# An attention and graph-attention layer pair on one core: copies, additions and value products in another order

## The chip, the cores and the metric

The kernel runs on 1 core of one Trainium2 chip. The metric is the device time of one execution in microseconds (us); a comparison of this kernel's times can tell about 0.2% apart. PE is the matmul engine TensorE, DVE is VectorE, ACT is ScalarE, POOL is GpSimd, SP is the engine that issues the transfers. SBUF is the memory the engines share, PSUM holds PE's results in eight banks.

## What is computed

Sixteen graphs of 512 nodes with 384 features each pass two layers. `x` is (16, 512, 384), `adj` is (16, 512, 512), boolean.

```python
h = jnp.maximum(_layernorm(x, axis=-1), 0.0)
x = x + _L0_gnn_ref(h, ..., adj)
h = jnp.maximum(_layernorm(x, axis=-1), 0.0)
x = x + _L1_gnn_ref(h, adj, ...)

# _L0: 6 heads of 64
scores = jnp.einsum('bhqd,bhkd->bhqk', q, k) / np.sqrt(HEAD_SIZE)
bias = jnp.where(graph_mask, 0.0, NEG)[:, None]
probs = jax.nn.softmax(scores + bias, axis=-1)
ctx = jnp.einsum('bhqk,bhkd->bhqd', probs, v)
return ctx @ Wf + bf

# _L1: 12 heads of 32
attn = attn_src + jnp.swapaxes(attn_dst, 2, 3)
attn = jnp.where(attn >= 0, attn, LEAKY_ALPHA * attn)
attn = jax.nn.softmax(jnp.where(mask, jnp.float32(-999.0), attn), axis=-1)
feat_out = jax.nn.elu(jnp.einsum('banm,bame->bane', attn, h) + b)
gate = jax.nn.sigmoid(feat_in @ H_w.T + H_b)
return gate * feat_out + (1.0 - gate) * feat_in
```

## The kernel before

One graph is a batch `b`; its 512 nodes are four tiles `t` of 128. The code writes out, for every engine, the order of its instructions by hand; semaphores join them, and each engine works strictly in its own order. One turn of the loop over batches is `layer2(b)` and then `attention(b + 1)`: the second layer of one batch is joined to the first layer of the next, whose queries, values and first scores are made while the second layer's aggregation runs.

Six banks are shared in a fixed rotation: `work0`, `work1` (numbers 0 and 1) and `score0` to `score3` (2 to 5). `HOME` says in which bank each product lands, and `LAYER2` and `attention_order()` in which order the users of a bank follow each other; a product may be written when the user before it has been drained (`bank_free`).

The first layer's heads go in three pairs `p`, two heads `i` at a time. For a pair and a tile, PE makes the scores (L1156), DVE adds the mask and takes the maxima (`maxima`, L822, two instructions), ACT takes the exps (`exps`, L576, two), DVE inverts the sums (`inverse`, L828), POOL scales the probabilities (`normalise`, L416, two). When a pair's four tiles are scaled, PE turns them in four steps c = 0 to 3 (`turn_probs`, L1173, 16 transposes of 64x64), one half into bank work0, the other into work1. `pT_copy` takes them out: DVE's (L832) empties work0, ACT's (L582) work1. The next step's turn needs both. `context` (L1190) multiplies with the values `v_tok`. Between these go the norms of the next batch (`turned_high` on ACT, L550, `turned_low` on DVE, L799), its keys (`query_key`, `qk_hi_copy` L557, `qk_low` L807) and the context's split (`ctx_high` L588, `ctx_low` L838).

The end of the batch before is done beside the attention, tile by tile: `positive` (DVE, L886), `elu` (ACT, L601), `difference` (DVE, L891), `add_out` (POOL, L458 and L460), then the store. These are the operations that `if fin:` guards.

In `layer2` the gate products come first (`gate_product`, bank 0 or 1), then `spread` (L1233) and the aggregation in `STEPS` = 12 steps n: DVE's `edges` (L867, three), ACT's `last_maxima` (L614, L617) with POOL's `last_edge` (L450), PE's `aggregate` (L1252, L1258). The value products of the next batch are `values` on PE (L1099, 9 instructions) and `value` on ACT (L562). The tail follows the last step: `turn_sums` (L1271, L1272) turns the sums of one tile into a bank, `inverse_den` (L873) and `divide` (L878) on DVE take them out, between the scores, maxima, exps and scalings of the next batch's pair 0.

## Time and profile before

| | us |
|---|---|
| median of 3 runs | 1788.58 |
| lowest and highest run | 1787.78, 1788.93 |
| the profiled execution | 1789.52 |
| its span | 1787.7 |
| PE busy | 1669.8 (93%) |
| DVE busy | 1331.6 (74%) |
| ACT busy | 1102.6 (62%) |
| POOL busy | 1035.6 (58%) |

The profile is of one execution. The span is counted from its first instruction to its last. Rows of a timeline give the start and the duration, then the line and what is written and read; an idle time in brackets is that of the engine just before the row, with who ended it. The times in rows count from the start of the span; the rows below are taken around one batch in the middle of the program, since all batches but the first and the last look alike.

### The profile page before, as it was taken

Reading aid. Unit: us, or ns where it says so; the run is one execution under the profiler, and the core shown is the slowest. Engines: PE = TensorE matmul, PEld = TensorE weight load, DVE = VectorE, ACT = ScalarE, POOL = GpSimd, SP = SyncE. Lnnn points to the kernel's source line nnn. Section 1 sums busy time; section 2 is a strip of 40 time slices with the busy share of each in tenths; the row PEclk is TensorE's granted clock in tenths of the full one; section 3 lists DMA queues with packets and bytes.
Section 4 is the critical chain, followed back from the end, with each engine's and each line's share of the span. In section 5 each row is a group of like instructions: output and inputs, shape, how many; then the busy total and the mean of one; then the engine's idle time right before and its main releaser. Section 6 shows DMA issues by size and latency. Waiting matters only on the chain.

```text
span 1787.7 us, 34621 instructions
## 1 busy us (share of the span) xinstructions
PE 1669.8 (93%) x12528; PEld 1021.7 (57%) x12528; DVE 1331.6 (74%) x3130; ACT 1102.6 (62%) x2231; POOL 1035.6 (58%) x1287
## 2 busy tenths in 40 slices
PE   6899999999999999999999999999999999999885
PEld 4474655647465574655657465574655746556462
DVE  4778687786878768677786877768777786876856
ACT  2666566675666656566665666666566665666653
POOL 4356565674656656565564646646575565655735
PEclk9899999999999999999999999999999999999997
DMA  4000101001010010100001010010100101000000
GB/s 156 19 19 11 50 7 37 19 16 45 7 54 7 15 40 8 54 7 25 30 12 50 7 37 25 11 44 7 54 7 15 41 12 50 7 19 19 10 10 18
DMA packets 38248, 48.24 MB, mean 27 GB/s; under 512 B 2624, under 2 KB 38080, under 8 KB 38080
## 3 DMA queue, kind: packets, MB, share of 16 engines
q1 hardware_dynamic: 38080, 46.03, 8.0%
q8 instruction: 102, 1.67, 0.4%
q14 instruction: 66, 0.54, 0.1%
HBM read 33.44 MB, written 12.58 MB: 26 GB/s over the span
## 4 chain that ended last, share of the span: by engine, by line
PE 74%; DVE 12%; ACT 6%; issue 3%; POOL 2%; DMA 0%; SPq 0%; DVEq 0%; POOLq 0%
PE work L1099 16%; PE score L1099 16%; PE acc L1258 8%; PE acc L1190 6%; PE acc L1252 6%; PE score L1156 6%; ACT arena L576 5%; PE work L1173 5%; DVE arena L867 4%; DVE sm L822 3%; PE work L1252 3%; POOL arena L416 2%; PE acc L1211 2%; PE score L1233 2%; PE score L1114 1%
## 5 line engine op out<-in xcount | busy, mean ns | idle before, releaser
L867 DVE SCALAR_TENSOR_TENSOR arena<-score,uqT,adjT 128x512 f32<-128x512 f32 x576 | 389.2, 745 | 33.3 <-PE score L1233 22.7
L416 POOL TENSOR_SCALAR arena<-arena,rinv 128x512 f32<-128x512 f32 x384 | 280.3, 746 | 186.1 <-DVE rinv L828 186.1
L576 ACT ACTIVATE arena<-sm,nmax 128x512 f32<-128x512 f32 x384 | 273.3, 714 | 126.2 <-DVE nmax L822 124.9
L450 POOL TENSOR_TENSOR arena<-arena,adjT 128x512 f32<-128x512 f32 x192 | 223.9, 1166 | 122.6 <-ACT arena L617 118.3
L822 DVE CUSTOM_DVE_ANT_0 sm<-score,mask 128x512 f32<-128x512 f32 x384 | 247.6, 685 | 56.8 <-issue 30.2
L1173 PEld LDWEIGHTS work<-ident_f,arena 64*128 64x128 f32 x3072 | 114.8, 140 | 180.8 <-issue 180.8
L1258 PE MATMUL acc<-arena,u_den 128*3 128x512 f32 x1536 | 200.8, 592 | 0.0
L1190 PE MATMUL acc<-arena,v_tok 128*64 128x512 f32 x768 | 197.7, 614 | 0.0
L423 POOL TENSOR_TENSOR rstd<-var,mhalf 128x1 f32<-128x1 f32 x128 | 68.7, 549 | 218.2 <-DVE var L786 218.2
L614 ACT ACTIVATE arena<-score,nqT 128x512 f32<-128x512 f32 x192 | 129.9, 677 | 100.8 <-PE score L1233 73.3
L1173 PE MATMUL work<-ident_f,arena 64*128 64x64 f32 x3072 | 138.0, 229 | 55.3 <-ACT arena L582 34.2
L832 DVE COPY arena<-work 128x512 f32<-128x512 f32 x192 | 130.9, 682 | 63.8 <-PE work L1173 63.7
L582 ACT ACTIVATE arena<-work 128x512 f32<-128x512 f32 x192 | 112.7, 587 | 94.0 <-PE work L1173 92.5
L1252 PE MATMUL acc<-arena 128*32 128x512 f32 x1024 | 135.2, 599 | 11.4 <-DVE arena L867 9.5
L617 ACT ACTIVATE arena<-arena,uqT 128x512 f32<-128x512 f32 x192 | 138.8, 723 | 6.2
L458 POOL TENSOR_TENSOR fin_g<-arena 128x384 f32<-128x384 f32 x64 | 69.1, 1080 | 114.1 <-DVE arena L891 113.7
L1258 PEld LDWEIGHTS acc<-arena,u_den 128*3 128x3 f32 x1536 | 42.4, 86 | 117.8 <-issue 117.8
L443 POOL TENSOR_TENSOR arena<-arena,uqT 128x384 f32<-128x384 f32 x64 | 61.3, 957 | 80.8 <-DVE uqT L1016 80.8
L1156 PE MATMUL score<-qk_hi 64*128 64x512 f32 x384 | 95.0, 481 | 5.2 <-DVE nmax L822 3.8
L544 ACT ACTIVATE hn<-xres,shift,rstd 128x384 f32<-128x384 f32 x64 | 45.4, 710 | 78.4 <-DVE shift L791 77.0
L807 DVE SCALAR_TENSOR_TENSOR qk_lo<-score,bias_c,qk_hi 128x512 fp32r<-128x512 f32 x64 | 47.9, 749 | 51.5 <-ACT qk_hi L557 51.5
L799 DVE SCALAR_TENSOR_TENSOR hT_lo<-score,hT_hi 128x384 fp32r<-128x384 f32 x112 | 59.0, 552 | 30.3 <-ACT hT_hi L550 30.2
(168 smaller groups left out, 3954.5 us busy)
## 6 DMA issues: line engine op xcount, KB each, us to landing
x_in<-in_x SPq DMA_DIRECT2D x16, 768.0 KB, 4.8
xb<-in_x SPq DMA_DIRECT2D x16, 768.0 KB, 4.6
out_x<-xres SPq DMA_DIRECT2D x64, 192.0 KB, 1.9
adj_u<-in_adj SPq DMA_DIRECT2D x16, 256.0 KB, 2.8
arena<-in_wk SPq DMA_DIRECT2D x1, 576.0 KB, 6.2
arena<-in_wq SPq DMA_DIRECT2D x1, 576.0 KB, 7.2
arena<-in_wv SPq DMA_DIRECT2D x1, 576.0 KB, 8.6
arena<-in_wf SPq DMA_DIRECT2D x1, 576.0 KB, 9.6
```

What stands on the lines that cost most here:

```text
L416: nc.gpsimd.tensor_scalar(pr, pr, rinv[:, p, t, i:i + 1], 1.0, ALU.mult, ALU.mult).then_inc(probs_ready, 1)
L450: nc.gpsimd.tensor_tensor(edge_at(n, HG - 1), t_ring[:, n % 2], adjT[:, n % TT], ALU.mult).then_inc(last_edge_ready, 1)
L576: nc.scalar.activation(probs[p % 2 * 2 + i][:, t], sm[:, n % NSM], ACT.Exp, scale=-1.0, bias=nmax[:, p, t, i:i + 1], accum_out=rsum[:, p, ...
L617: nc.scalar.activation(t_ring[:, n % 2], t_ring[:, n % 2], ACT.Identity, bias=uqT[:, c, DROW + h:DROW + h + 1]).then_inc(max_ready, 1)
L822: mark_drained(nc.vector.tensor_tensor_reduce(sm[:, n % NSM], bank_of(g, "s", p, t, i)[:], mask[:, t], 1.0, 3.0e38, ALU.add, ALU.min, nmax ...
L867: nc.vector.scalar_tensor_tensor(out=edge_at(n, j), in0=score[j][:], scalar=uqT[:, c, q:q + 1], in1=adjT[:, c], op0=ALU.max, op1=ALU.mult) ...
L1099: ins = nc.tensor.matmul(ps, l(c), r(c), start=(c == 0 and i == 0), stop=(c == FC - 1 and i == 2))
L1156: ins = nc.tensor.matmul(bank_of(g, "s", p, t, i)[:], l[rows, 0, p, q], r[rows, 1, p], start=(n == 0), stop=(n == len(terms) - 1))
L1173: ins = nc.tensor.transpose(bank_of(b, "turn", p, c, half)[:, at:at + DH0], probs[p % 2 * 2 + i][rows, t, c * P:(c + 1) * P], ident_f[rows ...
L1190: ins = nc.tensor.matmul(acc[p % 2][i * DH0:(i + 1) * DH0], v_tok[:, c, f:f + DH0], pT[c % 2][:, i], start=(c == 0), stop=(c == TT - 1))
L1252: ins = nc.tensor.matmul(num[j * DH1:(j + 1) * DH1], h_tok[:, c, f:f + DH1], edge_at(n, j), start=(c == 0), stop=(c == TT - 1), skip_group ...
L1258: ins = nc.tensor.matmul(acc[1][j * DH1:j * DH1 + NG], u_den[:, c, g, j], edge_at(n, j), start=(n == 0), stop=(n == STEPS - 1), skip_group ...
```

## The change

Six things change their place; no instruction is added or taken away.
- On ACT the copies of turned steps stand between the exps of single tiles, no longer behind those of two.
- On POOL the scalings of the third pair are done one after the other, and the last additions of tiles 1 to 3 come behind them.
- On DVE the positive parts and differences of tiles 1 to 3 come later, and some copies of turned steps earlier.
- The value product of tile 0 is made ahead of the first aggregation step and that of tile 1 in the place of the former one; the tanh of three gate tiles stands behind the maxima of steps 2, 3 and 6.
- In the tail, the score of tile 3 comes earlier, and the divide of tile 1 behind the maxima of tile 3.
- The first turn of each pair waits for the scaled tiles one by one.

```diff
--- before.py
+++ after.py
@@ -31,6 +31,8 @@
 ROWS = DROW + NH1
 NSM = 4
 
+TANH_AT = {2: 1, 3: 2, 6: 3}
+
 SPREADS = (3, 0, 1, 2)
 
 
@@ -40,7 +42,7 @@
 
 HOME = {
     ("k", 0): 2, ("k", 1): 3, ("k", 2): 5, ("q", 0): 1, ("q", 1): 4, ("q", 2): 1,
-    ("v", 0): 1, ("v", 1): 1, ("v", 2): 1, ("v", 3): 0,
+    ("v", 0): 0, ("v", 1): 1, ("v", 2): 1, ("v", 3): 0,
     ("out", 0): 3, ("out", 1): 4, ("out", 2): 5, ("out", 3): 0,
     ("adj", 0): 1, ("adj", 1): 2, ("adj", 2): 3, ("adj", 3): 4,
     ("norm2", 0): 5, ("norm2", 1): 0, ("norm2", 2): 2, ("norm2", 3): 3,
@@ -88,9 +90,9 @@
 LAYER2 = ([("out", t) for t in range(TT)] + [("adj", c) for c in range(TT)]
           + [("norm2", 0), ("norm2", 1), ("q", 0), ("norm2", 2), ("norm2", 3), ("q", 1),
              ("feat", 0), ("feat", 1), ("feat", 2), ("tok", 0), ("tok", 1), ("tok", 2), ("tok", 3),
-             ("gate", 0), ("gate", 1), ("uq", 0), ("gate", 2), ("gate", 3), ("q", 2), ("num", 1), ("v", 0)]
-          + both("s", 0, 0) + both("s", 0, 1) + [("v", 1), ("fin", 0)] + both("s", 0, 2) + [("v", 2), ("fin", 1)]
-          + both("s", 0, 3) + [("fin", 2), ("v", 3), ("fin", 3)] + both("s", 1, 0))
+             ("gate", 0), ("gate", 1), ("uq", 0), ("gate", 2), ("gate", 3), ("v", 0), ("q", 2), ("num", 1), ("v", 1)]
+          + both("s", 0, 0) + both("s", 0, 1) + [("fin", 0)] + both("s", 0, 2) + [("v", 2)] + both("s", 0, 3)
+          + [("fin", 1), ("fin", 2), ("v", 3), ("fin", 3)] + both("s", 1, 0))
 START_UP = ([("norm1", t) for t in range(TT)]
             + [("k", 0), ("q", 0), ("k", 1), ("q", 1), ("k", 2), ("q", 2), ("v", 0), ("v", 1), ("v", 2), ("v", 3)]
             + [x for t in range(TT) for x in both("s", 0, t)] + both("s", 1, 0))
@@ -464,14 +466,11 @@
                     normalise(g, 1, t)
                 if fin:
                     add_out(g - 1, 0)
-                normalise(g, 2, 0)
-                if fin:
-                    add_out(g - 1, 1)
-                for t in range(1, TT):
+                for t in range(TT):
                     normalise(g, 2, t)
                 if fin:
-                    add_out(g - 1, 2)
-                    add_out(g - 1, 3)
+                    for t in range(1, TT):
+                        add_out(g - 1, t)
 
             def add_bias(g):
                 pool.wait_ge(res_loaded, 16 * g + 16)
@@ -627,40 +626,39 @@
             def attention(g, more, fin):
                 pT_copy(g, 0, 0)
                 exps(g, 1, 1)
+                pT_copy(g, 0, 1)
                 exps(g, 1, 2)
-                pT_copy(g, 0, 1)
+                pT_copy(g, 0, 2)
                 exps(g, 1, 3)
                 if fin:
                     elu(g - 1, 0)
-                pT_copy(g, 0, 2)
+                pT_copy(g, 0, 3)
                 if more:
                     turned_high(g + 1, 0, 0)
                     turned_high(g + 1, 0, 1)
-                pT_copy(g, 0, 3)
                 exps(g, 2, 0)
+
+                pT_copy(g, 1, 0)
+                exps(g, 2, 1)
+                ctx_high(g, 0)
+                pT_copy(g, 1, 1)
+                exps(g, 2, 2)
+                pT_copy(g, 1, 2)
+                if more:
+                    turned_high(g + 1, 0, 2)
+                    turned_high(g + 1, 0, 3)
+                exps(g, 2, 3)
+                pT_copy(g, 1, 3)
                 if fin:
                     elu(g - 1, 1)
-                exps(g, 2, 1)
-
-                pT_copy(g, 1, 0)
-                ctx_high(g, 0)
-                exps(g, 2, 2)
-                pT_copy(g, 1, 1)
-                exps(g, 2, 3)
-                if fin:
                     elu(g - 1, 2)
-                pT_copy(g, 1, 2)
-                if more:
-                    turned_high(g + 1, 0, 2)
-                    turned_high(g + 1, 0, 3)
-                pT_copy(g, 1, 3)
+
+                pT_copy(g, 2, 0)
+                ctx_high(g, 1)
+                if more:
+                    qk_hi_copy(g + 1, 0, "k")
                 if fin:
                     elu(g - 1, 3)
-
-                pT_copy(g, 2, 0)
-                ctx_high(g, 1)
-                if more:
-                    qk_hi_copy(g + 1, 0, "k")
                 pT_copy(g, 2, 1)
                 if more:
                     qk_hi_copy(g + 1, 1, "k")
@@ -714,19 +712,20 @@
 
                 for n in range(STEPS):
                     last_maxima(b, n)
-                    if n < 3:
-                        tanh_gate(b, n + 1)
+                    if more and n == 1:
+                        value(b + 1, 0)
+                    if n in TANH_AT:
+                        tanh_gate(b, TANH_AT[n])
                     if more and n == 4:
                         qk_hi_copy(b + 1, 2, "q")
                     if n % TT == 1 and n > 1:
                         sums_copy(b, n // TT - 1)
                     if more and n == 8:
-                        value(b + 1, 0)
+                        value(b + 1, 1)
                 if more:
                     exps(b + 1, 0, 0)
                 sums_copy(b, NG - 1)
                 if more:
-                    value(b + 1, 1)
                     exps(b + 1, 0, 1)
                     value(b + 1, 2)
                     exps(b + 1, 0, 2)
@@ -905,58 +904,55 @@
                 pT_copy(g, 0, 1)
                 inverse(g, 1, 1)
                 maxima(g, 1, 3)
+                pT_copy(g, 0, 2)
+                inverse(g, 1, 2)
                 if fin:
                     dve.wait_ge(gate_ready, g * TT)
                     dve.wait_ge(h2p_ready, g * TT)
                     positive(g - 1, 0)
-                pT_copy(g, 0, 2)
-                inverse(g, 1, 2)
+                pT_copy(g, 0, 3)
+                inverse(g, 1, 3)
                 if fin:
                     difference(g - 1, 0)
-                inverse(g, 1, 3)
                 if more:
                     turned_low(g + 1, 0, 0)
                     turned_low(g + 1, 0, 1)
-                pT_copy(g, 0, 3)
                 maxima(g, 2, 0)
-                if fin:
-                    positive(g - 1, 1)
                 maxima(g, 2, 1)
 
                 pT_copy(g, 1, 0)
                 inverse(g, 2, 0)
-                if fin:
-                    difference(g - 1, 1)
                 maxima(g, 2, 2)
                 inverse(g, 2, 1)
                 pT_copy(g, 1, 1)
                 ctx_low(g, 0)
                 maxima(g, 2, 3)
                 inverse(g, 2, 2)
+                pT_copy(g, 1, 2)
+                if fin:
+                    positive(g - 1, 1)
+                if more:
+                    turned_low(g + 1, 0, 2)
+                    turned_low(g + 1, 0, 3)
+                pT_copy(g, 1, 3)
+                inverse(g, 2, 3)
                 if fin:
                     positive(g - 1, 2)
-                pT_copy(g, 1, 2)
-                inverse(g, 2, 3)
+                    difference(g - 1, 1)
+
+                pT_copy(g, 2, 0)
                 if fin:
                     difference(g - 1, 2)
-                if more:
-                    turned_low(g + 1, 0, 2)
-                pT_copy(g, 1, 3)
-                if more:
-                    turned_low(g + 1, 0, 3)
-                if fin:
                     positive(g - 1, 3)
-
-                pT_copy(g, 2, 0)
                 if more:
                     qk_low(g + 1, 0, "k")
                 pT_copy(g, 2, 1)
                 ctx_low(g, 1)
+                if fin:
+                    difference(g - 1, 3)
                 if more:
                     qk_low(g + 1, 1, "k")
                 pT_copy(g, 2, 2)
-                if fin:
-                    difference(g - 1, 3)
                 pT_copy(g, 2, 3)
                 ctx_low(g, 2)
                 if more:
@@ -1031,13 +1027,24 @@
                     maxima(b + 1, 0, 0)
                 dve.wait_ge(agg_done, (b + 1) * STEPS)
                 nc.vector.tensor_copy(denT, acc[1][:]).then_inc(den_drained, 1)
-                for t in range(TT):
-                    if more and t < TT - 1:
-                        maxima(b + 1, 0, t + 1)
-                    if more:
-                        inverse(b + 1, 0, t)
-                    inverse_den(b, t)
-                    divide(b, t)
+                if more:
+                    maxima(b + 1, 0, 1)
+                    inverse(b + 1, 0, 0)
+                inverse_den(b, 0)
+                divide(b, 0)
+                if more:
+                    maxima(b + 1, 0, 2)
+                    inverse(b + 1, 0, 1)
+                    maxima(b + 1, 0, 3)
+                    inverse(b + 1, 0, 2)
+                inverse_den(b, 1)
+                divide(b, 1)
+                inverse_den(b, 2)
+                divide(b, 2)
+                if more:
+                    inverse(b + 1, 0, 3)
+                inverse_den(b, 3)
+                divide(b, 3)
                 if more:
                     maxima(b + 1, 1, 0)
 
@@ -1162,11 +1169,10 @@
 
                 for half in range(2):
                     bank_free(pe, b, "turn", p, c, half)
-                if c == 0:
-                    pe.wait_ge(probs_ready, b * NS + tile_no(p, TT - 1, 1) + 1)
-                settle(pe)
                 for i in range(2):
                     for t in range(TT):
+                        if c == 0:
+                            pe.wait_ge(probs_ready, b * NS + tile_no(p, t, i) + 1)
                         for half in range(2):
                             rows = slice(half * DH0, (half + 1) * DH0)
                             at = (i * TT + t) * DH0
@@ -1329,6 +1335,8 @@
                 for j in SPREADS:
                     spread(b, 0, j)
                 gate_product(b, 3)
+                if more:
+                    values(b + 1, 0)
 
                 for n in range(STEPS):
                     if more and n == STEPS - 1:
@@ -1337,21 +1345,19 @@
                     if more and n == 1:
                         query_key(b + 1, 2, "q")
                     if more and n == 5:
-                        values(b + 1, 0)
+                        values(b + 1, 1)
                     if n in (1, 5):
 
                         for j in SPREADS:
                             spread(b, n // TT + 1, j)
                 if more:
                     scores(b + 1, 0, 1)
-                    values(b + 1, 1)
                 turn_sums(b, 0)
                 if more:
                     scores(b + 1, 0, 2)
                     values(b + 1, 2)
+                    scores(b + 1, 0, 3)
                 turn_sums(b, 1)
-                if more:
-                    scores(b + 1, 0, 3)
                 turn_sums(b, 2)
                 if more:
                     values(b + 1, 3)
```

ACT's order at the start of a batch's attention, first before. L576 is a pair of exps, L582 the copy of a turned step, L601 the elu, L550 the next batch's norms:

```order
L582 ACTIVATE arena<-work1 128x8x64
L576 ACTIVATE arena,rsum<-sm,nmax 128x512 x4
L582 ACTIVATE arena<-work1 128x8x64
L576 ACTIVATE arena,rsum<-sm,nmax 128x512 x2
L601 ACTIVATE arena<-arena 128x384
L582 ACTIVATE arena<-work1 128x8x64
L550 ACTIVATE hT1_hi<-score0 128x3x128
L550 ACTIVATE hT1_hi<-score1 128x3x128
L582 ACTIVATE arena<-work1 128x8x64
```

and now, with L575 for L576, L581 for L582, L600 for L601, L549 for L550:

```order
L581 ACTIVATE arena<-work1 128x8x64
L575 ACTIVATE arena,rsum<-sm,nmax 128x512 x2
L581 ACTIVATE arena<-work1 128x8x64
L575 ACTIVATE arena,rsum<-sm,nmax 128x512 x2
L581 ACTIVATE arena<-work1 128x8x64
L575 ACTIVATE arena,rsum<-sm,nmax 128x512 x2
L600 ACTIVATE arena<-arena 128x384
L581 ACTIVATE arena<-work1 128x8x64
L549 ACTIVATE hT1_hi<-score0 128x3x128
L549 ACTIVATE hT1_hi<-score1 128x3x128
```

The copy of the second step has moved from behind two pairs of exps (x4) to behind one (x2), and each copy after it likewise.

DVE's order in the tail, before, from the divide of the second tile on. L873 and L878 are the reciprocal and the divide of one finished tile, L822 the maxima, L828 the reciprocal of the exps' sums:

```order
L873 RECIPROCAL rden<-work0 128x12
L878 TENSOR_TENSOR arena<-work0,rden 128x384
L822 ISA sm,nmax<-score2,mask 128x512
L822 ISA nmax 128x1
L822 ISA sm,nmax<-score3,mask 128x512
L822 ISA nmax 128x1
L828 RECIPROCAL rinv<-rsum 128x2
L873 RECIPROCAL rden<-work1 128x12
L878 TENSOR_TENSOR arena<-work1,rden 128x384
L828 RECIPROCAL rinv<-rsum 128x2
L873 RECIPROCAL rden<-work1 128x12
L878 TENSOR_TENSOR arena<-work1,rden 128x384
```

and now (L872 and L877, L821, L827):

```order
L821 ISA sm,nmax<-score2,mask 128x512
L821 ISA nmax 128x1
L821 ISA sm,nmax<-score3,mask 128x512
L821 ISA nmax 128x1
L827 RECIPROCAL rinv<-rsum 128x2
L872 RECIPROCAL rden<-work0 128x12
L877 TENSOR_TENSOR arena<-work0,rden 128x384
L872 RECIPROCAL rden<-work1 128x12
L877 TENSOR_TENSOR arena<-work1,rden 128x384
```

The divide out of bank work0 has moved behind the two maxima and the reciprocal of the last tile of pair 0.

DVE's order in the third pair, before, from its first copy on. L832 is the copy of a turned step, L807 and L838 low halves, L891 a difference:

```order
L832 COPY arena<-work0 128x8x64
L807 SCALAR_TENSOR_TENSOR qk_lo<-score0,bias_c,qk_hi 128x512
L832 COPY arena<-work0 128x8x64
L838 SCALAR_TENSOR_TENSOR qk_lo<-acc1,bias_c,qk_hi 128x512
L807 SCALAR_TENSOR_TENSOR qk_lo<-score1,bias_c,qk_hi 128x512
L832 COPY arena<-work0 128x8x64
L891 SCALAR_TENSOR_TENSOR arena<-arena 128x384
L832 COPY arena<-work0 128x8x64
```

and now (L831, L806, L837, L890; L885 is a positive part):

```order
L827 RECIPROCAL rinv<-rsum 128x2
L885 SCALAR_TENSOR_TENSOR arena<-arena,hn 128x384
L890 SCALAR_TENSOR_TENSOR arena<-arena 128x384
L831 COPY arena<-work0 128x8x64
L890 SCALAR_TENSOR_TENSOR arena<-arena 128x384
L885 SCALAR_TENSOR_TENSOR arena<-arena,hn 128x384
L806 SCALAR_TENSOR_TENSOR qk_lo<-score0,bias_c,qk_hi 128x512
L831 COPY arena<-work0 128x8x64
L837 SCALAR_TENSOR_TENSOR qk_lo<-acc1,bias_c,qk_hi 128x512
L890 SCALAR_TENSOR_TENSOR arena<-arena 128x384
L806 SCALAR_TENSOR_TENSOR qk_lo<-score1,bias_c,qk_hi 128x512
L831 COPY arena<-work0 128x8x64 x2
```

Two positive parts and a difference stand ahead of the first copy, a difference and a positive part behind it, and the difference that stood behind the third copy has moved ahead of it.

## Rows read from the trace of the kernel before

**Rows 1.** Chain that ended last, in order of time: start, duration, what.

```profile
812.20 0.72 PE work L1173 x16
...
869.77 1.46 PE score L1219 x12
...
883.72 2.29 PE work L1099 x9
...
886.93 0.99 PE acc L1252 x8
...
887.93 0.86 PE acc L1258 x8
...
893.94 1.78 PE work L1099 x9
...
908.27 0.91 PE score L1156 x6
...
1018.96 0.33 PE work L1271 x3
```

**Rows 2.** PE's timeline, 862 to 966 us.

```profile
879.74 1.07 PE L1252 MATMUL acc<-arena 128*32 128x512 f32 x8 [0.59 <-DVE arena L867]
...
917.79 0.55 PE L1271 MATMUL work<-ident_f,arena 128*128 128x128 f32 x3 [0.21 <-DVE arena L878]
...
920.16 0.72 PE L1173 MATMUL work<-ident_f,arena 64*128 64x64 f32 x16 [0.81 <-POOL arena L416]
...
922.40 0.72 PE L1173 MATMUL work<-ident_f,arena 64*128 64x64 f32 x16
...
926.05 0.72 PE L1173 MATMUL work<-ident_f,arena 64*128 64x64 f32 x16 [0.81 <-ACT arena L582]
...
935.08 0.71 PE L1173 MATMUL work<-ident_f,arena 64*128 64x64 f32 x16 [1.02 <-ACT arena L582]
...
951.65 0.71 PE L1173 MATMUL work<-ident_f,arena 64*128 64x64 f32 x16
```

**Rows 3.** DVE's timeline, 896 to 966 us.

```profile
915.63 0.69 DVE L822 CUSTOM_DVE_ANT_0 sm<-score,mask 128x512 f32<-128x512 f32 x1 [0.25 <-PE score L1156]
...
916.93 0.21 DVE L873 RECIPROCAL rden<-work 128x12 f32<-128x12 f32 x1
...
919.57 0.69 DVE L822 CUSTOM_DVE_ANT_0 sm<-score,mask 128x512 f32<-128x512 f32 x1 [0.26 <-PE score L1156]
...
933.48 0.68 DVE L832 COPY arena<-work 128x512 f32<-128x512 f32 x1
...
941.16 0.68 DVE L832 COPY arena<-work 128x512 f32<-128x512 f32 x1
...
945.96 0.69 DVE L832 COPY arena<-work 128x512 f32<-128x512 f32 x1 [2.99 <-PE work L1173]
...
948.90 0.69 DVE L832 COPY arena<-work 128x512 f32<-128x512 f32 x1 [0.36 <-PE work L1173]
...
950.82 0.68 DVE L832 COPY arena<-work 128x512 f32<-128x512 f32 x1
```

**Rows 4.** ACT's timeline, 866 to 936 us.

```profile
886.28 0.69 ACT L614 ACTIVATE arena<-score,nqT 128x512 f32<-128x512 f32 x1 [2.65 <-PE score L1233]
...
908.76 0.58 ACT L625 ACTIVATE arena<-acc 128x512 f32<-128x512 f32 x1
...
920.30 0.72 ACT L576 ACTIVATE arena<-sm,nmax 128x512 f32<-128x512 f32 x1 [2.05 <-DVE nmax L822]
...
925.38 0.57 ACT L582 ACTIVATE arena<-work 128x512 f32<-128x512 f32 x1
```

**Rows 5.** Lines L886 and L891: duration ns min/median/max, first and last start, forms.

```profile
L886 DVE SCALAR_TENSOR_TENSOR arena<-arena,hn x64: 549/759/1343, 170.3 to 1777.4; 128x384 f32<-128x384 f32 x64
...
L891 DVE SCALAR_TENSOR_TENSOR arena<-arena x64: 528/557/1353, 171.9 to 1779.9; 128x384 f32<-128x384 f32 x64
```

**Rows 6.** POOL's timeline, 896 to 966 us.

```profile
952.04 1.00 POOL L458 TENSOR_TENSOR fin_g<-arena 128x384 f32<-128x384 f32 x1 [7.12 <-DVE arena L891]
```

More of the change, by code:

```diff
@@ L638, in attention @@
                     turned_high(g + 1, 0, 1)
-                pT_copy(g, 0, 3)
                 exps(g, 2, 0)
-                if fin:
-                    elu(g - 1, 1)
+                pT_copy(g, 1, 0)
                 exps(g, 2, 1)
-                pT_copy(g, 1, 0)
                 ctx_high(g, 0)
+                pT_copy(g, 1, 1)
                 exps(g, 2, 2)
-                pT_copy(g, 1, 1)
-                exps(g, 2, 3)
-                if fin:
-                    elu(g - 1, 2)
                 pT_copy(g, 1, 2)
@@ L655, in attention @@
                     turned_high(g + 1, 0, 3)
+                exps(g, 2, 3)
                 pT_copy(g, 1, 3)
                 if fin:
-                    elu(g - 1, 3)
+                    elu(g - 1, 1)
+                    elu(g - 1, 2)
                 pT_copy(g, 2, 0)
@@ L663, in attention @@
                     qk_hi_copy(g + 1, 0, "k")
+                if fin:
+                    elu(g - 1, 3)
                 pT_copy(g, 2, 1)
@@ L954, in attention @@
                 ctx_low(g, 1)
+                if fin:
+                    difference(g - 1, 3)
                 if more:
@@ L957, in attention @@
                 pT_copy(g, 2, 2)
-                if fin:
-                    difference(g - 1, 3)
                 pT_copy(g, 2, 3)
```

## The prediction

> **What bounds the kernel now.** I read the page first: by its busy times, in the table above, PE works for 93% of the span. The chain of waits gives the rhythm: the first turn of the first pair's probabilities, L1173 with 16 transposes, starts at 812.20 and again at 920.16, so a batch takes 107.96 us [rows 1, 2]. PE does the same instructions before and after the change, so only the moments in which PE stands can be won or lost. PE's timeline names them: 0.59 before the first aggregation step (879.74), 0.21 in the tail (917.79, for the divide), 0.81 before the first turn (920.16, for POOL's scaling), and 0.81 and 1.02 in the attention (926.05, 935.08, both for ScalarE's copy of half a turned step) [rows 2]. That is 3.4 us a batch. It is a ceiling: behind the last two VectorE runs with almost no gap from its maxima at 919.57 to its copy at 941.16 [rows 3], so a copy that ScalarE makes early soon meets a VectorE that is not earlier.
>
> Short names: T(p,c) is PE's turn of step c of pair p; its copies are the two halves that ScalarE and VectorE take out of the banks, which the next turn needs. A row's duration overlaps the next instruction's start by 0.08, and I count from start to start: 0.61 for one maximum, 0.6 for VectorE's copy, 0.66 for a low half of 512 columns (a copy and two of these are the 1.92 from 948.90 to 950.82), 0.48 for a difference, and 0.47 for a low half of as many columns [rows 3, 5].
>
> **Value product 0 moves ahead of the aggregation.** PE is free at 879.74 - 0.59 = 879.15, and its second aggregation step ends at 883.72. The product takes 1.78. A step behind other work takes 0.99 + 0.86 = 1.85, the next one 2 x 0.86 = 1.72; by 881.79 the awaited edges are there in any case. Now 879.15 + 1.78 + 1.85 + 1.72 = 884.5 [rows 1, 2]. PE pays 0.8 for 1.78, and everything to the end of the aggregation shifts by +0.8. Value product 1 takes the slot that product 0 had: nothing. ScalarE's copy of product 0 delays its own maxima by about 1, covered by the 2.65 that it idles before 886.28 [rows 4]; without that cover it would cost up to 1. The moved tanhs lie in the same idle.
>
> **The tail.** It starts at 908.27 + 0.8 = 909.05 and is one product shorter. Score 1 (0.91) ends at 909.96. Turning the sums needs ScalarE's copy of the last ones, which begins at 908.76 + 0.8 = 909.54; from the start of such a copy to PE's go are 926.05 - 925.38 = 0.67, so 910.21 [rows 1, 2, 4]. Then sums 0.59, score 0.9, product 1.79, score 0.9: the last score of pair 0 ends at 914.39, for 915.42 before (its maxima start 0.21 later, at 915.63). But product 3 goes into the bank of the second finished tile, and that tile's divide now stands behind the last maxima: 914.39 + 0.21 + 1.22 + 0.08 = 915.90, and from that pair's start to PE's go are 917.79 - 916.93 = 0.86 [rows 2, 3]. PE, done with the sums at 915.15, waits until 916.76: **a new stall of 1.6**. Product 3, sums and the first score of pair 1 end at 916.76 + 1.79 + 0.43 + 0.9 = 919.88, and T(0,0) starts at 919.9 for 920.16; POOL's last scaling, for which PE waited, hangs on a reciprocal that comes 0.4 earlier, and drops out. Gain here 0.25. But that score ended at 919.57 - 0.26 = 919.3 before. So VectorE's maxima of pair 1 begin 0.58 later, and ScalarE's exps, too: 920.88 for 920.30 [rows 3, 4].
>
> **The copies between exps.** T(0,1) follows the first exps by 922.40 - 920.30 = 2.10, so it comes at 922.98, 0.58 late. From there the order helps: ScalarE's next copy stands behind two exps and no longer four, and is done before PE arrives. T(0,2) follows T(0,1) by 926.05 - 922.40 = 3.65, 0.81 of it stall; now by 2.84: 925.8, a gain of 0.25, and T(0,3) keeps it at 928.3 [rows 2].
> VectorE now copies T(0,3) before the reciprocal, the difference and two low halves that stood ahead of it. That copy cannot start until the turn's 0.72 is over, at 929.0, and VectorE idles for some 0.9. Behind it come 0.6 + 0.08 + 0.48 + 0.94 and four maxima, 2.44: the copy of T(1,0) starts at 933.6, no earlier than 933.48, though a positive part has left that stretch. PE's go is 951.65 - 950.82 = 0.83 behind: T(1,1) at 934.4 for 935.08. To the copy of T(1,3) VectorE then has three copies 1.8, a low context 0.66, four maxima 2.44, three reciprocals 0.24, one positive part 0.76, low halves 0.94, together 6.84: 940.44 for 941.16. **Gain up to here 0.72** [rows 2, 3].
>
> **The third pair.** The displaced positive parts and differences run here. All but one lie in what VectorE idles before 945.96 (2.99) and cost nothing. Difference 3 (0.48) now stands between the copies of T(2,1) and T(2,2), where VectorE already was what PE waits for: 948.90 to 950.82, 1.92, and PE's T(2,3) at 951.65. Now 948.90 - 0.72 = 948.18, + 1.92 + 0.48 = 950.58, + 0.83 = 951.41 [rows 2, 3]. So **0.72 shrinks to 0.24**. Behind it PE is dense up to the next aggregation, and the 0.24 stays. POOL's last three additions, moved behind pair 2's scalings, end near 952, where the last one began at 952.04 before [rows 6]. The scalings are released at 941.1, behind the copy of T(1,3), and with two of some 0.75 are done near 942.9, before T(2,0) at 944.5: nothing; late by more than 1.6, they would hold it.
>
> **Waits inside the first turns.** The three turns with c = 0 now ask for each tile, 7 more waits each. No row shows such a wait between 64-column transposes. The nearest: L1219, 12 transposes with a wait at every third, takes 1.46; three of the sums' take 0.33: (1.46 - 4 x 0.33) / 4 = 0.035 a wait at most, so 0 to 21 x 0.035 = 0.7 us a batch [rows 1]. I take 0, since a first instruction behind other work (0.99 for 0.86) costs as much without a wait. A gain is excluded: in all three turns the last tile is there before PE comes.
>
> **Sum.** -0.25 us for 15 batches (the last one has no next): -3.8. The profiled execution took 1789.5 for its span of 1787.7 and is 0.9 over the median of the runs, 1788.58. From the median: 1784.8.
>
> **A rule against it.** Positive parts and differences have medians of 0.759 and 0.557 but reach 1.34 and 1.35 [rows 5]: something holds them at times, and POOL works beside them. The Trainium skill, SBUF — State Buffer, section "SBUF: two separate sides", says that a Vector operation with two SBUF inputs and a GpSimd operation that reads SBUF exclude each other, and that the later one blocks wholly. The trace has the long cases that this asks for; the new order puts these operations next to POOL's additions, and by the rule the time would be that of rival 2.
>
> **The rivals.**
> 1. VectorE is less tight than I count it (each step is a full duration, and the 0.9 idle may not arise), so that difference 3 finds room: 0.72 to 1.0 stay, 11 to 15 us, 1773.6 to 1777.6. Against it: between PE's own arrival at T(2,3) and its go lie only 0.2 now. Chance 0.17.
> 2. Slower: POOL's third addition starts by my times behind difference 2, at 946.3, and takes 2.1 to 2.2 with its two parts of 1.0 each [rows 6]: it ends at 948.5, only 0.9 ahead of difference 3. If it is later, difference 3 is held and takes up to 1.35 for 0.557 in the stretch that sets T(2,3): -0.24 + 0.8 = +0.55 a batch, +8: 1797. It decides from a delay of 0.9 on. Chance 0.13.
> 3. The waits cost their bound: -0.24 + 0.7 = +0.45 a batch, +7: 1795. Chance 0.08.
> 4. Nothing lasts: 0.8 paid in the aggregation, 0.58 at pair 1's entry and difference 3 eat it all: 1788 to 1789. Chance 0.14.
> My forecast, -0.6 to 0 a batch (1779.6 to 1788.6): 0.48.
>
> **How the numbers follow.** About 0.2% (3.6 us, 0.24 a batch) is what a measurement of this kernel can tell from no change, and my sum stands on that line. Of the 0.48 I put 0.28 beyond it, 0.19 within, 0.01 on the other side. Rival 1 is faster, rival 4 the same, rivals 2 and 3 slower but for 0.02. Faster 0.45, same 0.35, slower 0.20. The range reaches from rival 1's gain into rival 2's loss, 1774 to 1796.
>
> **What would show it.** Right: no idle before the first aggregation step, and that stretch's end 0.8 later; a new wait of PE in the tail for the divide, about 1.6; none for POOL at T(0,0); T(0,2) without a wait, T(1,1) with one for VectorE; T(2,3) with about 0.5 for VectorE's copy; a batch of 107.7. Wrong: T(2,3) without a wait (rival 1), L891 at 0.8 or more in the third pair (rival 2), first turns at 0.9 and more for 0.72 (rival 3). What would upset the sum most is the divide in the tail: a tenth there moves the entry of pair 1, and all behind it, by a tenth.

## The result: 0.6% slower

| | us |
|---|---|
| before, median of 6 runs | 1788.59 (1787.53 to 1789.78) |
| changed, median of 6 runs | 1796.53 (1793.63 to 1814.62) |
| ratio | 1.0057, 95% interval 1.0034 to 1.0079 |
| the profiled executions, span | 1787.7 and 1792.4 |

The forecast was 1784.8, range 1774 to 1796. The kernel got slower, by more than its runs are uncertain, and its median lies just outside the range. One of the six changed runs, 1814.62, had a mean granted clock of 0.941 where the others had 0.989 to 0.991. Six later runs of the same kernel took 1794.01 to 1795.95, ratio 1.0031 (1.0019 to 1.0043); their median, 1795.50, would lie just inside. The loss is therefore 0.3% to 0.6%, and the profiled execution (1794.22 for 1789.52) is on the low side of it.

The page first. PE's busy time is the same as before (1669.8), only the span is longer:

```profile
PE 1669.4 (93%) x12528; PEld 1017.6 (57%) x12528; DVE 1314.7 (73%) x3130; ACT 1102.2 (61%) x2231; POOL 1038.4 (58%) x1287
```

The list of waits of the changed kernel (engine, line, waited for whom: us in total, times, longest) names what PE waits for now. L1163 is a score product, L798 `turned_low`, L1106 a projection, L877 the divide, L1179 the turn, L831 VectorE's copy:

```profile
PE score L1163 <- DVE hT_lo L798: 23.6, 15, 1.6
PE work L1106 <- DVE arena L877: 20.7, 15, 1.7
PE work L1179 <- DVE arena L831: 8.4, 16, 0.8
```

The second and the third I had forecast, as 1.6 and 0.5 a batch; they are 1.4 (20.7 in 15) and 0.5. The first, 1.6 in each of 15 batches, I had not. In PE's timeline of one batch it is the row at 824.15:

```profile
769.76 1.16 PE L1239 MATMUL score<-r_rows,pick 128*128 128x512 f32 x4
774.02 1.07 PE L1258 MATMUL acc<-arena 128*32 128x512 f32 x8
...
809.97 0.44 PE L1106 MATMUL work<-wv_hi,hT_hi 128*128 128x384 f32 x1 [1.36 <-DVE arena L877]
...
813.22 0.71 PE L1179 MATMUL work<-ident_f,arena 64*128 64x64 f32 x16
...
816.25 0.68 PE L1179 MATMUL work<-ident_f,arena 64*128 64x64 f32 x15 [0.46 <-ACT arena L581]
...
818.65 0.71 PE L1179 MATMUL work<-ident_f,arena 64*128 64x64 f32 x16
...
821.11 0.72 PE L1179 MATMUL work<-ident_f,arena 64*128 64x64 f32 x16
...
824.15 0.51 PE L1163 MATMUL score<-qk_hi 64*128 64x512 f32 x2 [1.59 <-DVE hT_lo L798]
...
826.92 0.71 PE L1179 MATMUL work<-ident_f,arena 64*128 64x64 f32 x16
...
845.56 0.71 PE L1179 MATMUL work<-ident_f,arena 64*128 64x64 f32 x16 [0.50 <-DVE arena L831]
```

The stalls of [rows 2] are gone as forecast: none ahead of the aggregation (774.02), none for POOL at T(0,0) (813.22), none at T(0,2) (818.65) and none at T(1,1). In their place stand the divide, the later T(0,1), the score, and the copy at T(2,3). VectorE at the same place shows why the score waits:

```profile
820.26 0.86 DVE L885 SCALAR_TENSOR_TENSOR arena<-arena,hn 128x384 f32<-128x384 f32 x1
821.86 0.69 DVE L831 COPY arena<-work 128x512 f32<-128x512 f32 x1 [0.73 <-PE work L1179]
822.47 0.16 DVE L827 RECIPROCAL rinv<-rsum 128x2 f32<-128x2 f32 x1
822.54 0.54 DVE L890 SCALAR_TENSOR_TENSOR arena<-arena 128x384 f32<-128x384 f32 x1
822.99 1.01 DVE L798 SCALAR_TENSOR_TENSOR hT_lo<-score,hT_hi 128x384 fp32r<-128x384 f32 x2
...
825.29 0.69 DVE L821 CUSTOM_DVE_ANT_0 sm<-score,mask 128x512 f32<-128x512 f32 x1
...
827.67 0.69 DVE L831 COPY arena<-work 128x512 f32<-128x512 f32 x1 [1.07 <-PE work L1179]
```

`HOME` gives the norms of tiles 0 and 1 the banks score0 and score1, and the score of pair 2, tile 1 the same two. VectorE's low halves (822.99, until 824.0) are what empties them. They stand behind the copy at 821.86 now, which waits for the turn at 821.11; before, they were done ahead of it. PE is through with the score ahead by 822.6, waits for the low halves until 824.15, and T(1,0), which stands behind that score in its order, comes late too, and VectorE waits for it in turn (1.07).

To compare executions I use one measure: starts of PE's rows, counted from the first `spread` of the aggregation (876.41 before, 769.76 above), as the median over the batches 1 to 13 of the program, from the traces' records. A batch is the distance from one such start to the next.

| us behind the first spread | before | forecast | changed |
|---|---|---|---|
| second aggregation step | 5.39 | 6.4 | 6.01 |
| value product 3 | 39.38 | 40.35 | 40.21 |
| T(0,0) | 43.79 | 43.5 | 43.46 |
| T(0,1) | 46.03 | 46.57 | 46.49 |
| T(0,2) | 49.69 | 49.4 | 48.90 |
| second score of pair 2 (tile 1) | 53.47 | not given | 54.40 |
| T(1,0) | 56.23 | not given | 57.16 |
| T(1,1) | 58.70 | 58.0 | 58.69 |
| T(2,3) | 75.27 | 75.0 | 75.81 |
| the batch | 108.00 | 107.75 | 108.59 |

Up to T(0,2) the forecast holds, or names a later time than was measured. From T(0,2) to T(1,0) the changed kernel then takes 8.26 where the one before took 6.54.

### The profile page after: what moved, and what is told of

Same layout as the page of the kernel before. It is cut to its first block, busy times and chain, and to the rows that moved or that the text cites. A ratio compares the mean times of both kernels' runs of the same rounds, so it can differ in the third digit from the quotient of the medians.

```text
span 1792.4 us, 34573 instructions
## 1 busy us (share of the span) xinstructions
PE 1669.4 (93%) x12528; PEld 1017.6 (57%) x12528; DVE 1314.7 (73%) x3130; ACT 1102.2 (61%) x2231; POOL 1038.4 (58%) x1287
## 3 DMA queue, kind: packets, MB, share of 16 engines
q1 hardware_dynamic: 38080, 46.03, 8.0%
## 4 chain that ended last, share of the span: by engine, by line
PE 74%; DVE 14%; issue 6%; ACT 4%; POOL 1%; DMA 0%; SPq 0%; DVEq 0%; POOLq 0%
PE work L1106 19%; PE score L1106 16%; PE acc L1264 7%; PE acc L1196 6%; PE acc L1258 5%; PE work L1179 4%; PE score L1163 4%; DVE arena L831 4%; PE work L1258 3%; ACT arena L575 3%; DVE sm L821 3%; PE score L1239 2%; DVE arena L866 2%; DVE hT_lo L798 2%; PE acc L1217 2%
## 5 line engine op out<-in xcount | busy, mean ns | idle before, releaser
L575 ACT ACTIVATE arena<-sm,nmax 128x512 f32<-128x512 f32 x384 | 273.6, 716 | 122.1 <-DVE nmax L821 122.1
L821 DVE CUSTOM_DVE_ANT_0 sm<-score,mask 128x512 f32<-128x512 f32 x384 | 247.7, 686 | 62.1 <-issue 30.1
L831 DVE COPY arena<-work 128x512 f32<-128x512 f32 x192 | 131.2, 683 | 96.7 <-PE work L1179 96.6
L1179 PEld LDWEIGHTS work<-ident_f,arena 64*128 64x128 f32 x3072 | 113.8, 139 | 149.7 <-DVE arena L831 100.5
L581 ACT ACTIVATE arena<-work 128x512 f32<-128x512 f32 x192 | 113.9, 593 | 119.5 <-PE work L1179 118.5
L1179 PE MATMUL work<-ident_f,arena 64*128 64x64 f32 x3072 | 139.0, 229 | 25.2 <-DVE arena L831 8.4
L1163 PE MATMUL score<-qk_hi 64*128 64x512 f32 x384 | 95.9, 487 | 27.4 <-DVE hT_lo L798 23.6
L1106 PE MATMUL work<-wv_hi,hT_hi 128*128 128x384 f32 x192 | 69.9, 364 | 21.3 <-DVE arena L877 20.7
L1163 PEld LDWEIGHTS score<-qk_hi 64*128 64x128 f32 x384 | 39.2, 189 | 75.7 <-issue 43.9
```

The costliest lines, as they stand in the source:

```text
L575: nc.scalar.activation(probs[p % 2 * 2 + i][:, t], sm[:, n % NSM], ACT.Exp, scale=-1.0, bias=nmax[:, p, t, i:i + 1], accum_out=rsum[:, p, ...
L821: mark_drained(nc.vector.tensor_tensor_reduce(sm[:, n % NSM], bank_of(g, "s", p, t, i)[:], mask[:, t], 1.0, 3.0e38, ALU.add, ALU.min, nmax ...
L831: mark_drained(nc.vector.tensor_copy(pT_half[c % 2][:, :, 0], bank_of(b, "turn", p, c, 0).rearrange("p (a n) -> p a n", n=DH0)), b, "turn" ...
L1106: ins = nc.tensor.matmul(ps, l(c), r(c), start=(c == 0 and i == 0), stop=(c == FC - 1 and i == 2))
L1163: ins = nc.tensor.matmul(bank_of(g, "s", p, t, i)[:], l[rows, 0, p, q], r[rows, 1, p], start=(n == 0), stop=(n == len(terms) - 1))
L1179: ins = nc.tensor.transpose(bank_of(b, "turn", p, c, half)[:, at:at + DH0], probs[p % 2 * 2 + i][rows, t, c * P:(c + 1) * P], ident_f[rows ...
```

## The experiments

**The changed kernel with the norms first again, and the kernel before with the norms late.** Both edits move the same two pairs of calls across the copy of T(0,3), in opposite directions. They are not exact opposites on VectorE: in the kernel with the norms late, the reciprocal and difference 0 stay ahead of that copy.

```diff
 norms_first, from the changed kernel. ScalarE:
-                pT_copy(g, 0, 3)
                 if more:
                     turned_high(g + 1, 0, 0)
                     turned_high(g + 1, 0, 1)
+                pT_copy(g, 0, 3)
 VectorE:
+                if more:
+                    turned_low(g + 1, 0, 0)
+                    turned_low(g + 1, 0, 1)
                 pT_copy(g, 0, 3)
                 inverse(g, 1, 3)
                 if fin:
                     difference(g - 1, 0)
-                if more:
-                    turned_low(g + 1, 0, 0)
-                    turned_low(g + 1, 0, 1)
 norms_late, from the kernel before. ScalarE:
+                pT_copy(g, 0, 3)
                 if more:
                     turned_high(g + 1, 0, 0)
                     turned_high(g + 1, 0, 1)
-                pT_copy(g, 0, 3)
 VectorE:
+                pT_copy(g, 0, 3)
                 if more:
                     turned_low(g + 1, 0, 0)
                     turned_low(g + 1, 0, 1)
-                pT_copy(g, 0, 3)
```

> The changed kernel with one piece undone: ScalarE and VectorE take out the next batch's norm tiles 0 and 1 (turned_high, turned_low) ahead of the copy of T(0,3) again. Theory A (the second score of pair 2, tile 1, waits for the banks score0 and score1 that hold those norm tiles): the 0.93 us by which that score starts late after its neighbour (54.40 - 51.88 = 2.52 for 0.81 in the kernel before, behind the batch's first spread) goes away, T(1,0) starts at about 55.5 for 57.16 and T(2,3) at 75.0 to 75.3 for 75.81, a batch takes 107.8 to 108.1 for 108.59: 7 to 11 us faster than the changed kernel's 1796.5, 1785 to 1790. Rival B (the later entry of pair 1, T(0,1) at 46.49 for 46.03, is what costs the batch): the score's wait goes but T(2,3) stays at 75.6 to 75.8, 1793 to 1797.

> The kernel before with that piece alone: the norm tiles 0 and 1 are taken out behind the copy of T(0,3). Theory A: the second score of pair 2, tile 1 waits about 1 us, a batch takes 0.5 to 0.9 us more than 108.00, the time is 8 to 14 us over 1788.6. Rival B: nothing is lost, since VectorE has room there, within 2 us of before.

Norms first: 1784.05 us (1782.87 to 1785.24), ratio to before 0.9970 (0.9959 to 0.9982), just under the 1785 to 1790 that I expected; a batch 107.83. Norms late: 1811.94 us, ratio 1.0126 (1.0111 to 1.0141); a batch 109.52, 1.52 over before, for the 0.5 to 0.9 that I expected. PE's timeline, norms first and then norms late, at that score:

```profile
926.91 0.50 PE L1163 MATMUL score<-qk_hi 64*128 64x512 f32 x2 [0.86 <-DVE hT_lo L798]
```

```profile
943.70 0.50 PE L1156 MATMUL score<-qk_hi 64*128 64x512 f32 x2 [1.50 <-DVE hT_lo L799]
```

The one piece turns the change from 0.6% slower than before to 0.3% faster, and makes the old kernel slower by a wait of the same score for the same low halves. Theory A holds. Rival B falls as the cause of this wait: T(0,1) is at 46.50 in the kernel with the norms first too, and T(2,3) comes at 75.09, not at 75.6 or later. What the late entry costs beside it is measured further down, in tail_back. The wait has not gone wholly, 0.86 is left, because on ScalarE the norms stand behind two exps and an elu, and VectorE waits for them:

```profile
923.73 0.84 DVE L885 SCALAR_TENSOR_TENSOR arena<-arena,hn 128x384 f32<-128x384 f32 x1
925.74 1.02 DVE L798 SCALAR_TENSOR_TENSOR hT_lo<-score,hT_hi 128x384 fp32r<-128x384 f32 x2 [1.16 <-ACT hT_hi L549]
```

In the kernel with the norms late VectorE waits for ScalarE's norms as well, 0.35, behind a copy that itself waits for the turn:

```profile
941.49 0.69 DVE L832 COPY arena<-work 128x512 f32<-128x512 f32 x1 [0.81 <-PE work L1173]
942.53 1.02 DVE L799 SCALAR_TENSOR_TENSOR hT_lo<-score,hT_hi 128x384 fp32r<-128x384 f32 x2 [0.35 <-ACT hT_hi L550]
```

**The change in three parts,** each alone on the kernel before: the waits by tile (L1173's loop), the second layer (values, tanh, tail), the attention's orders (ScalarE, VectorE, POOL).

```diff
 waits by tile:
-                if c == 0:
-                    pe.wait_ge(probs_ready, b * NS + tile_no(p, TT - 1, 1) + 1)
-                settle(pe)
...
+                        if c == 0:
+                            pe.wait_ge(probs_ready, b * NS + tile_no(p, t, i) + 1)
```

The first edit also takes out `settle`, by which PE counts up a semaphore ahead of each of the twelve turns of a batch, and puts in 21 waits. So it is not so that nothing is added or taken away by the change; it is so for the instructions that work on data.

> The kernel before with only the waits inside the first turns (probabilities tile by tile). Theory: nothing in a steady batch (108.00), as the last tile is there before PE comes, except T(0,0), which can begin up to 0.7 before the last scaling is done and so up to 0.3 earlier; if that is kept, 2 to 4 us less in all. The wait's own bound would show as first turns longer than 0.49 from first to last start; I expect 0.49. Rival C: the waits are why the changed kernel's runs spread from 1793.6 to 1814.6, for 1787.5 to 1789.8 before: then this one spreads too.

> The kernel before with only the second layer's half of the change: value products moved, tanh moved, tail in another order. Theory A: the aggregation ends 0.6 later and T(0,0) 0.3 earlier as in the changed kernel, T(0,1) 0.46 later; then VectorE and ScalarE work in the old order, whose copies stand behind four exps, so the delay of 0.46 is carried: a batch 108.2 to 108.5, 3 to 7 us over before. Rival B (the tail is the whole loss): a batch 108.6, 8 to 9 us over. Gain of my first forecast: 107.8 or less, 3 us under.

> The kernel before with only the attention's half of the change: the orders of ScalarE, VectorE and POOL in the attention, without the second layer's moves and without the waits by tile. If the parts add up (0.59 a batch for all, 0.09 for the second layer's, -0.37 for the waits), it is worth +0.6 to +0.9 a batch, 1797 to 1803; if the waits gained only where POOL's scaling held T(0,0), which the changed kernel has not, it is +0.3 to +0.6, 1792 to 1797. The second score of pair 2, tile 1 waits about 1.7 in either case.

| alone on the kernel before | us | ratio | a batch |
|---|---|---|---|
| waits by tile | 1782.89 | 0.9965 (0.9952 to 0.9978) | 107.63 |
| second layer | 1789.28 | 1.0000 (0.9990 to 1.0010) | 108.09 |
| attention | 1798.08 | 1.0049 (1.0034 to 1.0064) | 108.53 |

The waits cost nothing, and on the kernel before they gain 0.37 a batch, more than the 2 to 4 us in all that I expected: T(0,0) starts at 43.05 for 43.79 and turns while POOL still scales the last tile. That `settle` is gone was not run apart from the waits; where no wait holds a turn nothing moved, T(2,2) follows T(2,1) by 1.65 with it and without. PE's row and POOL's, in that kernel:

```profile
916.26 0.82 PE L1172 MATMUL work<-ident_f,arena 64*128 64x64 f32 x16
```

```profile
914.06 2.69 POOL L416 TENSOR_SCALAR arena<-arena,rinv 128x512 f32<-128x512 f32 x4 [1.77 <-DVE rinv L828]
```

POOL is busy until 916.75, PE's turn began at 916.26 and lasts 0.82 for 0.72. T(0,1) is not earlier for it (46.09), but the scores between are, and T(0,2) is by 0.3. In a steady batch of the changed kernel this part gains little, since its T(0,0) waits for PE's own work: it starts at 43.46 with these waits and at 43.48 with the second layer's part alone, which lacks them. The second layer's part is worth nothing by itself. That is less of a loss than either theory expected: T(0,0) comes 0.31 earlier and T(0,1) 0.43 later, but T(0,2), which in the old order waits for ScalarE's copy anyway, only 0.07 later. The attention's orders are the loss, 0.53 a batch where the whole change costs 0.59, and the wait of the score stands in them (54.31). The three parts add up to 0.25 and not to 0.59, so the waits' 0.37 is not there in the whole, as the second alternative for attention_alone said (its time, 1798.08, is a little over the 1797 given there). The runs of none of the three spread as the changed kernel's first six did (rival C falls: 1782.43 to 1783.69 for the waits).

**Mending one term after the other.** Each starts from the kernel with the norms first.

```diff
 diff3_behind, VectorE, third pair:
-                if fin:
-                    difference(g - 1, 3)
                 if more:
                     qk_low(g + 1, 1, "k")
                 pT_copy(g, 2, 2)
+                if fin:
+                    difference(g - 1, 3)
 tail_back, PE (VectorE's tail as in the kernel before):
                     values(b + 1, 2)
-                    scores(b + 1, 0, 3)
                 turn_sums(b, 1)
+                if more:
+                    scores(b + 1, 0, 3)
 all_mended: both, and turned_high / turned_low of tiles 0 and 1 ahead of
 exps(g, 1, 3) on ScalarE and of positive(g - 1, 0) on VectorE.
```

> norms_first with difference 3 again behind the copy of T(2,2). Theory D (the difference stands in the stretch of VectorE that PE waits for): T(2,3) at 74.6 behind the first spread for 75.09, which is PE's own arrival (T(2,2) at 72.87 + 1.66 and a little); all of it stays, a batch 107.35 for 107.83, 7 us under norms_first: 1777. Rival (the wait only moves to the context or to the copy of T(2,3)): T(2,3) earlier, but a batch above 107.7, 1782 to 1784.

> norms_first with the tail's order of the kernel before (a divide after each pair of maxima, the second tile's sums turned ahead of the last score), but with the value products where the change put them. Theory E (the bank of the second finished tile makes PE stand 1.5 to 1.7 in the tail and brings pair 1's first scores late): no wait of PE for the divide, the score of pair 1 ends at 41.5 to 41.8 behind the first spread for 43.01, T(0,1) at 45.0 to 45.4 for 46.50; T(2,3) at 74.0 to 74.6 for 75.09, a batch 106.8 to 107.3, 1768 to 1776. Rival F (behind the entry VectorE and the exps set the pace and take it all back): T(0,1) early, T(2,3) at 75, 1782 to 1785. Rival G (POOL's scaling now makes T(0,0) wait and the entry gains nothing).

> norms_first with both of these edits, and with the two norm tiles taken out ahead of the exps of tile 3 (ScalarE) and of the positive part (VectorE). If each is worth what it is alone and the earlier norms take away the rest of the wait of the second score of pair 2, tile 1 (0.99 left in norms_first), a batch takes 106.0 to 106.8: 1757 to 1769. If the stretch's pace is VectorE's, the sum falls short: 1768 to 1776.

| | us | ratio to before | T(0,1) | T(1,0) | T(2,3) | a batch |
|---|---|---|---|---|---|---|
| norms first | 1784.05 | 0.9970 | 46.50 | 56.44 | 75.09 | 107.83 |
| difference 3 behind | 1778.19 | 0.9936 (0.9922 to 0.9950) | 46.50 | 56.43 | 74.62 | 107.37 |
| tail back | 1766.61 | 0.9873 (0.9859 to 0.9886) | 45.31 | 55.26 | 73.91 | 106.67 |
| all three | 1742.57 | 0.9739 (0.9725 to 0.9752) | 45.32 | 54.13 | 72.30 | 105.05 |

Difference 3 is worth 0.46 a batch, about its own 0.48. T(2,3), without and with it, the second from the kernel with the norms first:

```profile
944.53 0.71 PE L1179 MATMUL work<-ident_f,arena 64*128 64x64 f32 x16
```

```profile
948.32 0.71 PE L1179 MATMUL work<-ident_f,arena 64*128 64x64 f32 x16 [0.50 <-DVE arena L831]
```

The tail's new order costs 1.16 a batch against the old order of the tail, a little more than I expected: with the old order of divides and the moved product T(0,1) comes 1.19 earlier, and T(2,3) keeps it (1.18). Rivals F and G fall: VectorE does not set the pace behind T(0,1), each step there follows the entry of pair 1. Against the kernel before, the changed kernel pays for this only 0.46 at T(0,1); the rest of the 1.16 is a gain of the moved product that it does not get. Taking the norms out earlier still was not run alone. By subtraction it is worth the rest: 107.83 - 0.46 - 1.16 = 106.21, and the kernel with all is at 105.05; the way from T(0,3) to T(1,0) has shrunk from 5.08 to 3.95. The expected sum of 106.0 to 106.8 was too cautious. PE is busy for 96% of the span, and the score no longer waits for the low halves; what is left in that stretch is 0.21 for a divide, 0.46 and 0.16 for copies:

```profile
893.08 0.55 PE L1266 MATMUL work<-ident_f,arena 128*128 128x128 f32 x3 [0.21 <-DVE arena L877]
...
897.73 0.68 PE L1168 MATMUL work<-ident_f,arena 64*128 64x64 f32 x15 [0.46 <-ACT arena L581]
...
908.17 0.72 PE L1168 MATMUL work<-ident_f,arena 64*128 64x64 f32 x16 [0.16 <-DVE arena L831]
```

**What the moved value products are worth then.** all_mended with the second layer of the kernel before (products 0 and 1 and the tanhs in their old places):

> all_mended with the second layer's code of the kernel before: value products 0 and 1 and the tanh where they were, the tail as before; the waits by tile stay. What the moved value product is worth once the rest is mended: by PE's idle ahead of the first aggregation step (0.6 to 0.8) and by the tail that is one product shorter, a batch takes 0.9 to 1.3 more than 105.05: 105.9 to 106.4, 1756 to 1765. If the moved product is worth nothing then, 1743.

1756.86 us (1756.16 to 1758.69), ratio 0.9822 (0.9806 to 0.9838), a batch 105.82. These moves together are worth 0.77 a batch, somewhat under the expected 0.9 to 1.3.

**The changed kernel once more.**

> The changed kernel once more, unaltered, for the spread of its runs (1793.6 to 1814.6, one of six at a mean granted clock of 0.941). If the spread belongs to the kernel, some of these runs are above 1798 at a clock under 0.99 as well; if that was an odd execution, all lie within 1793 to 1798.

1794.01 to 1795.95, all within the band of the second alternative. The spread did not come back; why one of the first six took 1814.62 is open.

## Why the prediction was wrong

The step that failed is in the part on the copies between exps: "Behind it come 0.6 + 0.08 + 0.48 + 0.94 and four maxima, 2.44". I let VectorE run through its list, and I asked of each wait of PE which copy it wants, but not of each score product in whose bank it lands. The move of the low halves behind the copy of T(0,3) was in the sum as 0.94 of VectorE's time; its price is the wait of the score whose banks they empty, a term that the sum does not have: 1.59 of PE, of which 0.86 stays with the norms first; the difference is 108.59 - 107.83 = 0.76 a batch, 15 times, 11.4 us. It turns the forecast of -0.24 into +0.52; measured was +0.59.

With that one piece undone the kernel took 1784.05, for a forecast of 1784.8. That this is so close is in part luck. T(0,2) came 0.5 earlier than forecast, the score that the forecast does not have still waited, and VectorE stood 1.16 for ScalarE's norms where the forecast has it stand some 0.9 for the turn; together they put T(1,1) at 57.96 for 58.0. With the norms out early enough (all_mended) T(1,1) is at 55.75, 2.2 earlier, of which the tail explains 1.2.

Point by point, by the medians.
- **Value product 0.** Right. The end of the second step is later by 0.6, not 0.8: behind another product of the same kind it costs less than my 1.78 (in the chain of the changed kernel the 18 instructions of both take 3.17, 1.6 for each product).
- **The tail.** Right in mechanism, the size a little high: the forecast stall for the divide was 1.6, measured are 1.36 in the batch shown and 1.4 in the mean. T(0,0) came 0.33 earlier for 0.25 and T(0,1) 0.46 later for 0.58. The weight of it was right too: the prediction says that what moves the entry of pair 1 moves all behind it, and in tail_back 1.19 at T(0,1) arrives as 1.18 at T(2,3).
- **The copies between exps.** T(0,2) gained 0.79, not 0.25: I moved the score and the context behind T(0,1) with their old distance, 2.84, in which there was idle time as well (now 2.41). The score behind T(0,1) starts 0.87 after it in the row below, of the kernel before, where T(0,1) is at 922.40; in the changed kernel it starts 0.50 after it (816.25, 816.75). This error went the other way and hid part of the loss.

```profile
923.27 0.50 PE L1156 MATMUL score<-qk_hi 64*128 64x512 f32 x2
```

- **T(1,1) with a wait for VectorE.** Wrong: T(1,0) is late, and VectorE waits for it.
- **The third pair.** Right: 0.50 of wait at T(2,3), 0.46 of worth.
- **Waits inside the turns.** Right that they cost nothing: T(0,0), T(1,0) and T(2,0) take 0.49 from first to last start before and after. That they can't gain holds for a steady batch of the changed kernel. It does not hold for the kernel before, where POOL is the last to be done (0.37 a batch), nor for the changed kernel's first batch, whose T(0,0) begins on the first tiles at 44.84 and waits for POOL between them.
- **POOL's additions.** L890 stayed at a median of 548 ns and difference 3 at 0.55: rival 2 did not occur. The third addition (its second part is L462) ended at 843.07, 0.63 ahead of difference 3 at 843.70, and the last one began behind it:

```profile
842.07 1.00 POOL L462 TENSOR_TENSOR xres<-fin_g,xres 128x384 f32<-128x384 f32 x1
844.33 1.00 POOL L460 TENSOR_TENSOR fin_g<-arena 128x384 f32<-128x384 f32 x1 [1.25 <-DVE arena L890]
```

```profile
843.70 0.55 DVE L890 SCALAR_TENSOR_TENSOR arena<-arena 128x384 f32<-128x384 f32 x1
```

The rule of the Trainium skill, SBUF — State Buffer, section "SBUF: two separate sides", was neither needed nor refuted here, since no addition met the difference on the path.

- **The rest of the span.** The 14 full distances cost 8.4, but the profiled spans differ by 4.7: the last distance is 1.4 shorter (103.97 for 105.38), the first spread of the program comes 1.9 earlier (118.23 for 120.15), and what follows the last one gains 0.4. I had counted the first and the last batch like the others. How much of the start is a lasting gain is open: T(0,1) of the first batch starts at 55.51 for 58.03, but at 56.84 in the second trace of the changed kernel, whose first spread is at 119.65.

My rivals missed it as well. The slower ones that I priced were a blocked operation and the cost of the waits themselves; the true one was a bank.

## What to carry to other kernels

When work that empties a bank is moved, look up who writes that bank next, and on which engine's order that writer stands; the time of the moved work itself (0.94 here, for a wait of 1.59) does not tell the price. A list of banks by name, gone through once for every moved drain, would have given this wait before the run. And a stall that is moved to the entry of a stretch without slack is paid in full at its end.

## What was not expected of the hardware

Turns that wait for their tiles one by one start on the first tiles while GpSimd scales the last: 0.74 earlier, for 0.10 more in the turn itself. In the first batch, where TensorE had stood for 4.63 ahead of T(0,0), the turn takes 1.12 for 0.72, and the next one, at 58.03, too. In the trace of the kernel before:

```profile
52.70 1.12 PE L1173 MATMUL work<-ident_f,arena 64*128 64x64 f32 x16 [4.63 <-POOL arena L416]
...
58.03 1.12 PE L1173 MATMUL work<-ident_f,arena 64*128 64x64 f32 x16
```

The granted clock goes with it. Each row below has a stretch and its length, then the busy time of PE, PEld, DVE, ACT and POOL (instructions in brackets), and then the granted share of TensorE's clock:

```profile
47.70:52.70 5.00, 0.37 (x5) 0.04 (x2) 2.87 (x6) 4.97 (x9) 4.74 (x6) 0.98 0.00 0
52.70:56.60 3.90, 2.51 (x24) 1.75 (x24) 3.68 (x7) 0.67 (x2) 0.00 (x0) 0.50 0.00 0
56.60:60.00 3.40, 3.40 (x28) 2.60 (x28) 3.24 (x11) 3.40 (x12) 0.00 (x0) 0.50 0.01 2
812.00:840.00 28.00, 25.42 (x248) 14.96 (x248) 23.21 (x62) 21.54 (x52) 18.52 (x22) 1.00 0.06 22
```

After 5.00 in which PE was busy for 0.37, it has half its clock (1.2 of 2.4 GHz) in both stretches with the long turns, and the whole of it from 812 to 840, where the turns take 0.72. In the changed kernel's first batch it is half as well around T(0,1), which takes 1.05:

```profile
55.51 1.05 PE L1179 MATMUL work<-ident_f,arena 64*128 64x64 f32 x16
```

```profile
55.51:56.56 1.05, 1.05 (x20) 1.05 (x18) 1.05 (x5) 1.05 (x3) 0.00 (x0) 0.50 0.00 0
```
